# A graph network kernel on one core: a second quad of message gates computed in the first attention phase, with fewer VectorE instructions in both attention phases

## The chip, the cores and the metric

The kernel runs on one core of one Trainium2 chip. TensorE, VectorE, ScalarE, GpSimd and SyncE each run their own instruction stream in order and wait for one another on semaphores; DMA queues move data. The metric is the device time of one execution in microseconds.

## What is computed

A feature matrix x (12500 nodes, 256 columns) goes through two layers of graph attention and one layer of gated messages over the same 200000 edges, which are sorted by target node (`dst`).

```python
def gat_conv(h, src, dst, W, al, ar, residual):     # 4 heads of 64
    feat = (h @ W).reshape(N, H, D)
    e = leaky_relu(el[src] + er[dst], 0.2)
    ex = exp(e - segment_max(e, dst)[dst])
    a = ex / segment_sum(ex, dst)[dst]
    rst = segment_sum(feat[src] * a[:, :, None], dst)
    ...
# message layer, attr is (200000, 64)
gate = sigmoid(silu(attr @ W1 + b1) @ W2 + b2)       # 256 columns for each edge
aggr = segment_sum(gate * h[src], dst)
upd = silu(concat([h, aggr]) @ U1 + c1) @ U2 + c2
```

The gates need only the edge attributes and the weights of the message layer; they depend on neither attention layer.

## The kernel before

**Turns and visits.** The edges are cut into blocks of 128. A "visit" is one block of edges against one tile of 128 target nodes; a turn of each loop handles U = 16 visits, and each loop has NI = 104 turns, written two by two (p = 0 and 1 are the two buffers). Four visits are a quad (QUAD = 4). The tables of visits are made at the start. Then come three long loops: `attend` for layer 1, `attend` for layer 2, and `pass_messages`. Shorter stages (projections, renewal of the nodes, the last linear layers) lie around them.

**Attention turn i.** GpSimd issues 16 indirect DMAs (L1171), each of which gathers 128 source rows of 260 numbers into `G`; they are for turn i + 2, and before every second one it waits until TensorE has summed two more visits of turn i (`summed`). ScalarE multiplies the rows of visits 0 to 11 by their weights (L1313), VectorE those of visits 12 to 15 (L1411). TensorE sums each visit with a one-hot matrix (`sums`, L1220) into one of four PSUM banks, and VectorE adds each bank to the node accumulator `acc` (`add`, L1427). The first visit of a turn also scales the old accumulator by `keep` (L1423, four instructions). Between these, the generators `prepare` on TensorE and VectorE make the softmax weights of turn i + 1, one step after each of the visits listed in `after`:

```python
after = {5, 6, 7, 9, 11, 15}                                    # TensorE
after, hot_after = {0, 4, 5, 6, 8, 10, 12, 14}, {1, 2, 3, 13}   # VectorE
```

The steps on VectorE are: `hotT`; the two scans over the turned logits; the carry; `er` and `low`; the scans from the right start; `diff`, on which ScalarE's two exponentials wait (`weights`, L1282 and L1283); `shrink`; `keep`. TensorE's last step, after visit 15, broadcasts `shrink` into PSUM for `keep` (L1211).

**Early gates.** In layer 2 alone, each attention turn also computes the gates of its first quad: TensorE turns the attributes (`gate_turn`, after visit 0), VectorE copies them (`gate_copy`, L1404, after visit 1), TensorE multiplies (`gate_first`, L1235, after visit 3), ScalarE takes silu (after visit 6), TensorE multiplies again (`gate_second`, after visits 8 and 10), ScalarE takes tanh (after visits 10 and 11), and SyncE stores 512 KB to DRAM. In layer 1 SyncE copies 480 KB of edge attributes per turn from the input to `M.attr`, DRAM to DRAM.

**Message turn i.** Quad 0 takes its gates from DRAM (`early`), quads 1 to 3 compute theirs: `turn` (L1735), a copy on VectorE (L1840), `first` (L1745), silu (L1798), `second` in two halves (L1758, L1760), tanh (L1805). VectorE weighs the gathered rows by the gates (`weigh`, L1852), two visits at a time, and makes the one-hot matrices (L1861); TensorE sums (L1768), VectorE adds (L1870). GpSimd gathers 16 blocks of 128 rows (L1714) for turn i + 2, each behind the sum of the same visit of turn i.

## Time and profile before

| | |
|---|---|
| median of 3 runs | 8424.54 us (8400.38 to 8435.15) |
| the profiled execution | 8438.46 us, its span 8436.7 us |
| attention loop of layer 1 | its first accumulation starts at 445.2 us |
| attention loop of layer 2 | 2877.3 us |
| message loop | first gates are applied at 5474.3 us |
| busy in the span | TensorE 78%, VectorE 69%, GpSimd 63%, ScalarE 51% |

How to read the rows further down. A stretch is given as its start and end and its length, then for TensorE's matmuls, its weight loads, VectorE, ScalarE and GpSimd the busy us (and instructions), then the clock that was granted to TensorE as a share of full speed, the mean busy share of the DMA engines, and GB/s. A timeline row is start, duration in us, engine, line, operation, output <- inputs, shape, count, and in brackets the idle time before it and what ended that. A group row has count | busy us, mean ns of one | idle us before them and its releasers. A row of one line's instructions has count, shortest/median/longest ns, first and last start. "issue" is idle time in which the engine waited for nothing that the profile shows. An fp32 matmul shows as two records.

### The profile page before, as it was taken

The page shows a single profiled execution, that of the slowest core. Times are in us where ns is not written, and L with a number is a line of the kernel's source. Part 1 is how long each engine was busy: PE and PEld are TensorE (multiplying, and loading weights), DVE is VectorE, ACT ScalarE, POOL GpSimd, SP SyncE. Part 2 cuts the span into 40 slices and gives each one's busy share as a digit, 9 for nine tenths or more (in the row PEclk, how much of TensorE's full clock was granted, in tenths as well). Part 3 has the DMA queues.
Part 4 walks back from the last instruction along what each step waited for, and adds up shares of the span by engine and source line. Part 5 has one row for each costly group of instructions (what it writes and reads, how often), then busy time and mean ns, then how long its engine had stood idle before and what let it go on. Part 6 is the DMA issues. An engine that isn't in the chain of part 4 may idle for free. (4 is left out here: it accounts for less than half of the span.)

```text
span 8436.7 us, 163589 instructions
## 1 busy us (share of the span) xinstructions
PE 6571.9 (78%) x31396; PEld 4607.8 (55%) x31397; DVE 5832.4 (69%) x16875; ACT 4308.1 (51%) x14006; POOL 5350.7 (63%) x5301
## 2 busy tenths in 40 slices
PE   0578787887777588888888883099999999999989
PEld 0444444444444455555555552077777777777778
DVE  4577777777777677787777777766666666666633
ACT  0455555555554477777778875433333333333322
POOL 1277777777774577777777773266666666666620
PEclk9866767667777788988888896599999999999999
DMA  3455555555554455555555556544444444444433
GB/s 61 136 147 153 150 152 151 153 151 153 152 150 144 143 154 154 155 154 153 155 153 155 156 152 176 170 122 120 124 120 124 121 124 121 124 121 123 121 109 109
DMA packets 783293, 1173.56 MB, mean 139 GB/s; under 512 B 455137, under 2 KB 544658, under 8 KB 781540
## 3 DMA queue, kind: packets, MB, share of 16 engines
q0 software_dynamic: 266736, 753.44, 32.4%
q1 hardware_dynamic: 516420, 419.47, 16.9%
q8 instruction: 19, 0.31, 0.0%
q14 instruction: 38, 0.31, 0.0%
q10 hardware_dynamic: 80, 0.02, 0.0%
HBM read 1032.44 MB, written 192.74 MB: 145 GB/s over the span
## 5 line engine op out<-in xcount | busy, mean ns | idle before, releaser
L1171 POOL DMA_INDIRECT attend_G<-table,attend_index x3392 | 3412.7, 1006 | 1198.2 <-issue 871.7
L1220 PE MATMUL attend_psP<-attend_G,attend_hot 128*128 128x260 f32 x6656 | 2603.2, 511 | 357.1 <-DVE all_acc L1427 135.7
L1313 ACT ACTIVATE attend_G<-attend_G 128x64 f32<-128x64 f32 x9984 | 2427.1, 336 | 6.8
L1714 POOL DMA_INDIRECT messages_G<-h,messages_index x1696 | 1783.5, 1052 | 856.3 <-PE messages_psP L1768 439.6
L1220 PEld LDWEIGHTS attend_psP<-attend_G,attend_hot 128*128 128x128 f32 x6656 | 1379.1, 238 | 974.9 <-DVE all_acc L1427 394.8
L1427 DVE TENSOR_TENSOR all_acc<-all_acc,attend_psP 128x260 f32 x3120 | 1307.3, 419 | 180.4 <-PE attend_psP L1220 68.6
L1760 PE MATMUL messages_psG<-messages_W,messages_hidden 128*128 128x256 f32 x4992 | 1251.9, 380 | 0.0
L1760 PEld LDWEIGHTS messages_psG<-messages_W,messages_hidden 128*128 128x128 f32 x4992 | 855.0, 191 | 163.9 <-issue 0.3
L1805 ACT ACTIVATE messages_gate<-messages_psG 128x512 f32<-128x512 f32 x624 | 372.6, 597 | 1056.9 <-PE messages_psG L1760 1056.9
L1852 DVE SCALAR_TENSOR_TENSOR messages_G<-messages_gate,messages_G 128x512 f32<-128x512 f32 x624 | 431.9, 692 | 634.7 <-ACT messages_gate L1805 633.2
L1870 DVE TENSOR_TENSOR all_acc<-all_acc,messages_psP 128x256 f32 x1664 | 696.5, 419 | 247.4 <-DVE messages_G L1852 85.7
L1768 PE MATMUL messages_psP<-messages_G,messages_hot 128*128 128x256 f32 x3328 | 865.1, 382 | 0.0
L1798 ACT ACTIVATE messages_hidden<-messages_psH,messages_b 128x256 f32<-128x256 f32 x1252 | 490.2, 475 | 665.6 <-PE messages_psH L1745 665.6
L1768 PEld LDWEIGHTS messages_psP<-messages_G,messages_hot 128*128 128x128 f32 x3328 | 615.6, 190 | 109.7 <-issue 34.5
L1282 ACT ACTIVATE attend_shrink<-attend_old 1x4 f32<-1x4 f32 x210 | 42.9, 204 | 1074.0 <-DVE attend_diff L1386 1067.7
L1333 DVE TENSOR_TENSOR attend_hot<-all_col,attend_local_c 128x512 f32<-128x512 f32 x840 | 573.9, 684 | 0.0
L1745 PE MATMUL messages_psH<-messages_rbfT,messages_W 64*128 64x256 f32 x2504 | 356.0, 403 | 155.2 <-DVE messages_rbfT L1840 155.2
L1248 PE MATMUL attend_psH<-attend_V,attend_hidden 128*128 128x256 f32 x1664 | 428.8, 388 | 0.0
L1235 PE MATMUL attend_psH<-attend_rbfT,attend_V 64*128 64x256 f32 x832 | 180.3, 573 | 270.2 <-DVE attend_rbfT L1404 209.4
L1758 PE MATMUL messages_psG<-messages_b_wide,messages_ones_wide 128*128 128x256 bf16 x1248 | 343.4, 275 | 48.2 <-ACT messages_hidden L1798 48.2
L1423 DVE SCALAR_TENSOR_TENSOR all_acc<-all_acc,attend_keep,attend_psP 128x65 f32 x832 | 178.6, 277 | 288.6 <-PE attend_psP L1220 288.6
L1745 PEld LDWEIGHTS messages_psH<-messages_rbfT,messages_W 64*128 64x128 f32 x2504 | 217.5, 186 | 278.8 <-issue 243.1
(253 smaller groups left out, 7759.8 us busy)
## 6 DMA issues: line engine op xcount, KB each, us to landing
attend_local_b<-local_row SPq DMA_DIRECT2D x212, 512.0 KB
attend_G<-table,attend_index POOLq DMA_INDIRECT x3392
gates<-attend_gate SPq DMA_DIRECT2D x106, 512.0 KB
messages_early<-gates SPq DMA_DIRECT2D x106, 512.0 KB
attr<-in_edge_attr_dram SPq DMA_DIRECT2D x104, 480.0 KB
messages_rbf<-attr SPq DMA_DIRECT2D x1272, 32.0 KB
messages_G<-h,messages_index POOLq DMA_INDIRECT x1696
table<-project_row POOLq DMA_DIRECT2D x48, 520.0 KB, 3.7
```

The source lines that it names most:

```text
L1171: pool.indirect_dma_start(G[:, p, u, :], None, M.table, bass.IndirectOffsetOnAxis(index[:, p, u:u + 1], 0))\
L1220: pe.matmul(psP[:, u % BANKS, 0:ROW], hot[:, p, u, :], G[:, p, u, :], start=True, stop=True).then_inc(summed, 1)
L1313: ins = act.activation(row, row, ACT.Copy, scale=G[:, p, u, h * HW + D:h * HW + HW])
L1333: dve.tensor_tensor(hot[:, p, part, :], K.col[:, :].unsqueeze(1).broadcast_to([P, U // 4, P]), local_c[:, p, part].unsqueeze(2).broadcast_ ...
L1427: ins = dve.tensor_tensor(s, s, psP[:, u % BANKS, 0:ROW], ALU.add)
L1714: pool.indirect_dma_start(G[:, p, u, :], None, M.h3, bass.IndirectOffsetOnAxis(index[:, p, u:u + 1], 0))\
L1745: mm = pe.matmul(psH[:, g, m * 2 * P:(m + 1) * 2 * P], W1[rows, m * P:m * P + P], rbfT[rows, :], start=True, stop=True)
L1760: mm = pe.matmul(out, hidden[:, slot, m, e:e + P], W2[:, m, :], start=False, stop=(m == 1))
L1768: pe.matmul(psP[:, c, k, :], hot[:, p, s * Q + v, :], G[:, p, s * Q + v, :], start=True, stop=True).then_inc(summed, 1)
L1798: ins = act.activation(hidden[:, s, m, n * 2 * P:(n + 1) * 2 * P], psH[:, n, m * 2 * P:(m + 1) * 2 * P], ACT.Silu, bias=b1[:, m:m + 1])
L1852: dve.scalar_tensor_tensor(G[:, p, u:u + 2, :], values, 1.0, G[:, p, u:u + 2, :], ALU.add, ALU.mult)\
L1870: dve.tensor_tensor(a, a, psP[:, c, v % 2, :], ALU.add).then_inc(added, 1)
```

## The change

1. `attend` takes the weights of the gates in both layers. Each layer computes one quad of gates in each turn: layer 1 quad 0, layer 2 quad 2 (`EARLY = (0, 2)`). The message loop reads both from DRAM (two tables of gates, 512 KB each per turn) and computes quads 1 and 3 alone (`LATER = (1, 3)`).
2. Layer 1 now needs the attributes in `M.attr` while they are still being copied. So four chunks of 512 KB and a rest of 3392 rows are copied ahead of its loop, and then each of the first 92 turns copies the chunk that is needed four turns later.
3. The chain of a quad of gates is spread over two turns: `gate_turn` after visit 13 and `gate_copy` after visit 14 of the turn before, `gate_first` after visit 1, silu after 3, `gate_second` after 6 and 8, tanh after 9 and 11.
4. On VectorE 11 instructions go from each attention turn: `keep` is now summed up in PSUM by three small matmuls from a table `taken` and from `shrink`, and VectorE only copies it; `shrink` needs no VectorE step; `carry`, `last` and a copy are gone; two `ends` become one; the four accumulations of visit 0 become one multiplication and one addition. One step of VectorE's `prepare` is gone while `after` stays, so `keep` is now taken after visit 12.
5. In the message loop TensorE puts each half of `second` behind a half of `sums`, VectorE adds before it weighs where the gates are computed, and SyncE loads the gather indices ahead of its waits for the other tables.

```diff
@@ attend, VectorE @@
-                dve.wait_ge(shrink_up, i + 1)
-                dve.tensor_copy(shrink[:, H:2 * H], goes_on[0:1, p, 0:1].broadcast_to([1, H]))
-                dve.tensor_scalar(shrink[:, 0:H], shrink[:, 0:H], goes_on[0:1, p, 0:1], None, ALU.mult).then_inc(shrunk_up, 1)
-                yield
-
-                link.run(dve.tensor_copy(first_n[:, :], hotT[:, 0, 0:1]))
                 dve.wait_ge(keep_in, i + 1)
-                dve.tensor_scalar(other[:, :], keep_p[:, H:2 * H], first_n[:, 0:1], -1.0, ALU.mult, ALU.mult)
-                link.run(dve.tensor_scalar(same[:, :], keep_p[:, 0:H], first_n[:, 0:1], None, ALU.mult))
-                dve.scalar_tensor_tensor(keep[:, p, :], other[:, :], 1.0, same[:, :], ALU.add, ALU.add).then_inc(keep_up, 1)
+                dve.tensor_copy(keep[:, p, :], keep_p).then_inc(keep_up, 1)
...
                 if u == 0:
-                    for h in range(H):
-                        s = acc[:, bass.ds(t * ROW + h * HW, HW)]
-                        ins = dve.scalar_tensor_tensor(s, s, keep[:, p, h:h + 1], psP[:, u % BANKS, h * HW:h * HW + HW],
-                                                       ALU.mult, ALU.add)
...
+                    dve.tensor_tensor(kept, kept, keep[:, p, :].unsqueeze(2).broadcast_to([P, H, HW]), ALU.mult).then_inc(scaled, 1)
+                    dve.wait_ge(scaled, i + 1)
+                s = acc[:, bass.ds(t * ROW, ROW)]
+                dve.tensor_tensor(s, s, psP[:, u % BANKS, 0:ROW], ALU.add).then_inc(added, 1)
...
-                        if gates is not None and u == 1:
-                            gate_copy(i)
+                        if u == 14:
+                            gate_copy(i + 1)
@@ attend, TensorE @@
-                hold(pe, shrunk_up, i + 1, passed_pe)
-                pe.matmul(keep_p, K.ones[:, :], shrink[:, :], start=True, stop=True).then_inc(keep_in, 1)
+                hold(pe, shrink_up, i + 1, passed_pe)
+                pe.wait_ge(hot_up, 4 * i + 1)
+                pe.matmul(keep_p, K.ones[:, :], K.every[0:1, 0:H], start=True, stop=False)
+                pe.matmul(keep_p, hot[0:1, p, 0, :], taken[:, p, :], start=False, stop=False)
+                pe.matmul(keep_p, hot[0:1, p, 0, :], shrink[:, :], start=False, stop=True).then_inc(keep_in, 1)
@@ pass_messages, TensorE @@
                         if n2:
                             turn(n2.number, n2.p, n2.s, n2.j)
-                        if n1:
-                            second(n1.number, 0, n1.slot)
                         pe.wait_ge(hot_up, q + 1)
                         sums(q, p, s, 0)
                         if n2:
                             first(n2.number)
                         if n1:
+                            second(n1.number, 0, n1.slot)
+                        sums(q, p, s, 1)
+                        if n1:
                             second(n1.number, 1, n1.slot)
-                        sums(q, p, s, 1)
```

How the order of instructions moves is shown at three places.

VectorE, the end of an attention turn, from the addition of visit 12 to that of visit 15; before:

```order
L1427 TENSOR_TENSOR all_acc<-all_acc,attend_psP 128x260
L1390 COPY attend_shrink<-attend_goes_on 1x4
L1391 TENSOR_SCALAR attend_shrink<-attend_shrink,attend_goes_on 1x4
...
L1427 TENSOR_TENSOR all_acc<-all_acc,attend_psP 128x260
L1333 TENSOR_TENSOR attend_hot<-all_col,attend_local_c 128x512
...
L1427 TENSOR_TENSOR all_acc<-all_acc,attend_psP 128x260
L1394 CAST attend_first_n<-attend_hotT 128x1
...
L1396 TENSOR_SCALAR attend_other<-attend_psE,attend_first_n 128x4
L1397 TENSOR_SCALAR attend_same<-attend_psE,attend_first_n 128x4
...
L1398 SCALAR_TENSOR_TENSOR attend_keep<-attend_other,attend_same 128x4
...
L1427 TENSOR_TENSOR all_acc<-all_acc,attend_psP 128x260
```

And now:

```order
L1441 TENSOR_TENSOR all_acc<-all_acc,attend_psP 128x260
L1414 COPY attend_keep<-attend_psE 128x4
...
L1441 TENSOR_TENSOR all_acc<-all_acc,attend_psP 128x260
L1361 TENSOR_TENSOR attend_hot<-all_col,attend_local_c 128x512
...
L1441 TENSOR_TENSOR all_acc<-all_acc,attend_psP 128x260
L1420 COPY attend_rbfT<-attend_psH 128x256
...
L1441 TENSOR_TENSOR all_acc<-all_acc,attend_psP 128x260
```

`keep` moved from behind visit 14 to behind visit 12 and is one copy, the `shrink` step is gone, the one-hot step (`attend_hot`) stands behind `keep`, and the copy for the gates of the next turn stands behind visit 14.

TensorE, the start of an attention turn with gates, from visit 0 on; before (each `attend_psP` row is the sum of one visit):

```order
L1220 MATMUL attend_psP<-attend_G,attend_hot 128x260
...
L1227 MATMUL attend_psH<-all_ident,attend_rbf 128x128 x2
...
L1220 MATMUL attend_psP<-attend_G,attend_hot 128x260
...
L1220 MATMUL attend_psP<-attend_G,attend_hot 128x260
...
L1220 MATMUL attend_psP<-attend_G,attend_hot 128x260
...
L1235 MATMUL attend_psH<-attend_rbfT,attend_V 128x256 x4
...
L1220 MATMUL attend_psP<-attend_G,attend_hot 128x260
```

And now:

```order
L1251 MATMUL attend_psP<-attend_G,attend_hot 128x260
...
L1251 MATMUL attend_psP<-attend_G,attend_hot 128x260
...
L1266 MATMUL attend_psH<-attend_rbfT,attend_V 128x256 x4
...
L1251 MATMUL attend_psP<-attend_G,attend_hot 128x260
...
L1251 MATMUL attend_psP<-attend_G,attend_hot 128x260
```

The turning of the attributes (`attend_psH<-all_ident,attend_rbf`) left this place for visit 13 of the turn before, and the multiplication of the turned attributes moved from behind visit 3 to behind visit 1.

TensorE in the message loop, one quad and the start of the next; before:

```order
L1768 MATMUL messages_psP<-messages_G,messages_hot 128x256 x2
...
L1745 MATMUL messages_psH<-messages_rbfT,messages_W 128x256 x4
L1758 MATMUL messages_psG<-messages_b_wide,messages_ones_wide 128x256
L1760 MATMUL messages_psG<-messages_W,messages_hidden 128x256 x2
L1758 MATMUL messages_psG<-messages_b_wide,messages_ones_wide 128x256
L1760 MATMUL messages_psG<-messages_W,messages_hidden 128x256 x2
...
L1768 MATMUL messages_psP<-messages_G,messages_hot 128x256 x2
L1735 MATMUL messages_psX<-all_ident,messages_rbf 128x128 x2
...
L1758 MATMUL messages_psG<-messages_b_wide,messages_ones_wide 128x256
L1760 MATMUL messages_psG<-messages_W,messages_hidden 128x256 x2
L1758 MATMUL messages_psG<-messages_b_wide,messages_ones_wide 128x256
L1760 MATMUL messages_psG<-messages_W,messages_hidden 128x256 x2
```

And now, quads 0 and 1 (quad 0 computes the gates of quad 1, and in quad 1 the attributes of quad 3 are turned):

```order
L1788 MATMUL messages_psP<-messages_G,messages_hot 128x256 x2
L1778 MATMUL messages_psG<-messages_b_wide,messages_ones_wide 128x256
L1780 MATMUL messages_psG<-messages_W,messages_hidden 128x256 x2
L1778 MATMUL messages_psG<-messages_b_wide,messages_ones_wide 128x256
L1780 MATMUL messages_psG<-messages_W,messages_hidden 128x256 x2
...
L1755 MATMUL messages_psX<-all_ident,messages_rbf 128x128 x2
...
L1788 MATMUL messages_psP<-messages_G,messages_hot 128x256 x2
...
L1765 MATMUL messages_psH<-messages_rbfT,messages_W 128x256 x4
...
L1788 MATMUL messages_psP<-messages_G,messages_hot 128x256 x2
...
L1788 MATMUL messages_psP<-messages_G,messages_hot 128x256 x2
```

Every second quad has no `messages_psG` rows left, and where they stand each half follows a pair of sums.

## Rows read from the trace of the kernel before

**Rows 1.** busy time of every engine in one stretch of each phase

```profile
1055.00:2000.00 945.00, 754.85 (x2569) 442.14 (x2567) 749.79 (x2614) 538.94 (x2250) 702.89 (x722) 0.70 0.54 152
4000.00:5000.00 1000.00, 813.92 (x4004) 543.53 (x4003) 790.73 (x2716) 795.00 (x2671) 740.62 (x736) 0.90 0.55 155
6000.00:7000.00 1000.00, 931.10 (x4916) 721.04 (x4917) 609.58 (x1248) 334.01 (x726) 679.87 (x646) 1.00 0.44 122
```

**Rows 2.** one line's instructions in each phase, from first to last

```profile
L1423 DVE SCALAR_TENSOR_TENSOR all_acc<-all_acc,attend_keep,attend_psP x416: 270/276/285, 445.2 to 2621.6; 128x65 f32 x139
L1423 DVE SCALAR_TENSOR_TENSOR all_acc<-all_acc,attend_keep,attend_psP x416: 271/276/285, 2877.3 to 5128.8; 128x65 f32 x139
L1852 DVE SCALAR_TENSOR_TENSOR messages_G<-messages_early,messages_G x210: 678/682/723, 5474.3 to 8059.9; 128x512 f32<-128x512 f32 x105
```

**Rows 3.** groups by line: the gathers in a stretch of each phase

```profile
L1171 POOL DMA_INDIRECT attend_G<-table,attend_index x1099 | 1072.2, 976 | 374.9 <-issue 290.6 <-PE attend_psP L1220 81.5 <-DMA attend_index<-src_col 2.7
L1171 POOL DMA_INDIRECT attend_G<-table,attend_index x1248 | 1258.9, 1009 | 441.9 <-issue 305.8 <-PE attend_psP L1220 133.1 <-DMA attend_index<-src_col 3.0
L1714 POOL DMA_INDIRECT messages_G<-h,messages_index x646 | 680.5, 1053 | 320.4 <-PE messages_psP L1768 167.7 <-issue 152.7
```

**Rows 4.** timeline of TensorE in the message phase

```profile
6503.42 0.38 PE L1735 MATMUL messages_psX<-all_ident,messages_rbf 128*128 128x128 f32 x2
6503.64 0.27 PE L1758 MATMUL messages_psG<-messages_b_wide,messages_ones_wide 128*128 128x256 bf16 x1
6506.54 1.14 PE L1745 MATMUL messages_psH<-messages_rbfT,messages_W 64*128 64x256 f32 x8
6509.57 1.03 PE L1768 MATMUL messages_psP<-messages_G,messages_hot 128*128 128x256 f32 x4
6510.44 0.27 PE L1758 MATMUL messages_psG<-messages_b_wide,messages_ones_wide 128*128 128x256 bf16 x1
6512.39 1.03 PE L1768 MATMUL messages_psP<-messages_G,messages_hot 128*128 128x256 f32 x4
```

**Rows 5.** timeline of GpSimd and VectorE in the message phase

```profile
6515.03 0.95 POOL L1714 DMA_INDIRECT messages_G<-h,messages_index  x1 [0.30 <-issue]
6518.97 0.68 DVE L1861 TENSOR_TENSOR messages_hot<-all_col,messages_local_c 128x512 f32<-128x512 f32 x1
6519.09 1.38 POOL L1714 DMA_INDIRECT messages_G<-h,messages_index  x1 [0.30 <-issue]
```

**Rows 6.** waits from 3300 to 5000 us, in attention phase 2

```profile
PE attend_psH L1235 <- DVE attend_rbfT L1404: 151.0, 55, 3.0
ACT attend_gate L1297 <- PE attend_psH L1248: 259.6, 156, 4.2
POOL attend_G L1171 <- PE attend_psP L1220: 133.1, 286, 2.7
```

**Rows 7.** timeline of VectorE and TensorE, attention phase 2

```profile
4013.40 0.14 DVE L1394 CAST attend_first_n<-attend_hotT 128x1 f32<-128x1 bf16 x1
4014.26 0.42 DVE L1427 TENSOR_TENSOR all_acc<-all_acc,attend_psP 128x260 f32 x1
4016.31 0.86 DVE L1423 SCALAR_TENSOR_TENSOR all_acc<-all_acc,attend_keep,attend_psP 128x65 f32 x4 [1.63 <-PE attend_psP L1220]
4019.08 1.98 PE L1235 MATMUL attend_psH<-attend_rbfT,attend_V 64*128 64x256 f32 x8 [2.92 <-DVE attend_rbfT L1404]
4033.07 0.70 PE L1220 MATMUL attend_psP<-attend_G,attend_hot 128*128 128x260 f32 x2 [0.24 <-DVE all_acc L1427]
4034.18 0.35 PE L1211 MATMUL attend_psE<-attend_shrink,all_ones 1*128 1x8 f32 x2 [0.40 <-DVE attend_shrink L1391]
```

**Rows 8.** timeline, first gather of each attention phase

```profile
391.33 1.03 POOL L1171 DMA_INDIRECT attend_G<-table,attend_index  x1 [9.91 <-DMA attend_index<-src_col]
2817.87 1.01 POOL L1171 DMA_INDIRECT attend_G<-table,attend_index  x1 [9.09 <-DMA attend_index<-src_col]
```

365 lines of the change are left out of this document (194 added, 171 removed).

## The prediction

> **What bounds the kernel now.** I began with the busy time by stretch [rows 1]. In the message phase TensorE is busy for 931.1 of 1000 us at the full granted clock (2.4 GHz), with VectorE at 61% and GpSimd at 68%: that phase hangs on TensorE. In the attention phases no engine stands out (TensorE 80% and 81%, VectorE 79% both times, GpSimd 74%), and the granted clock is 0.70 in phase 1, a mean over its two levels, and 0.90 in phase 2.
>
> Then the length of a turn, from the first and last start of an instruction that comes in each [rows 2]: phase 1 (2621.6 - 445.2) / 103 = 21.13 us, phase 2 (5128.8 - 2877.3) / 103 = 21.86 us, message phase (8059.9 - 5474.3) / 104 = 24.86 us, less about 1.4 us in all because the last start is that of a turn's second half: 24.84 us. The three loops are 7.0 of 8.4 ms.
>
> Third, the gathers [rows 3]. GpSimd's busy share hides its real limit: between two gathers lie 0.30 us even where nothing holds them up [rows 5], so a turn can't be shorter than 16 x (mean + 0.30). That is 16 x 1.276 = 20.42 us in phase 1, 16 x 1.309 = 20.94 us in phase 2, and 16 x 1.353 = 21.65 us in the message phase. So both attention phases already lie within 0.7 and 0.9 us of the pace of the gathers, and only the message phase has 3.2 us between the two. This floor decides what the change is worth.
>
> **The message loop.** One computed quad in three leaves TensorE. Its cost by the starts of the operations [rows 4]: turning 6503.42 to 6503.64, 0.22 us; `first` and the first half of `second` 6506.54 to 6509.57, 3.03 us; the other half 6510.44 to 6512.39, 1.95 us; together 5.20 us. If TensorE stayed the bound, with its idle 1.7 us a turn unchanged, a turn would be 24.84 - 5.20 = 19.64 us. That is below the gathers' floor, so the limit changes hands and GpSimd sets the turn.
>
> The floor itself moves a little. An undisturbed gather takes 0.95 us; the one that starts at 6519.09, while VectorE makes a one-hot matrix (6518.97), takes 1.38 [rows 5]. The mean of 1.053 is 0.10 us above 0.95, 1.65 us a turn, which I put down to the 12 long VectorE instructions of a turn (8 weighings, 4 one-hots); the change keeps all 12. Gathers fill 21.65 of 24.84 us now and will fill all of the turn, so they meet these more often: 1.65 / 0.87 = 1.9 us. With 16 x 1.25 = 20.0 us this makes 21.9 us. The bounds are 20.0 us (never met) and 22.9 us (as much again as 1.0 us of waiting for TensorE); 21.65 is the nearest row, and I take 21.9 because the gathers get denser. The term: (21.9 - 24.84) x 104 = **-306 us**. The second table of gates adds 512 KB a turn and takes off four loads of 32 KB; the DMA engines are busy for 44% there, 55% in the attention phases [rows 1], and the tables have half a turn to land, so that costs nothing as long as the gathers' landings aren't late. The gather indices are loaded earlier, which removes a wait that is hardly there.
>
> Here the Trainium skill speaks (SBUF — State Buffer, "Who interferes with whom"): a VectorE instruction with two SBUF inputs contends with a GpSimd instruction that reads SBUF, whereas the same list infers that `tensor_tensor` does not stall descriptor generation. By the second statement the one-hots would lengthen no gather. By this trace gathers beside them are longer (1.38 against 0.95 us).
>
> **The attention loops.** Phase 1 now gets what phase 2 had: its turn gains the gate work. ScalarE goes from 538.9 / 945 to 795.0 / 1000 of the time, 12.1 to 17.4 us a turn [rows 1, 2], still under 20.4; TensorE's extra matmuls come with a better clock, as phase 2 shows (0.90 with gates, 0.70 without). So the price of the gates by the rows is 21.86 - 21.13 = 0.73 us a turn at the old order, on a turn that then loses something:
> - The chain of the gates. In phase 2 TensorE waits 151.0 us in 78 turns, 1.9 us each, for VectorE's copy of the turned attributes [rows 6]; one such wait is 2.92 us [rows 7]. With the turning a turn ahead the copy is there. Bounds 0 and 1.9 us a turn; VectorE's additions are queued right behind, so I take half, 1.0 us. ScalarE's 3.3 us of waits before its tanh (259.6 / 78) lie on an engine with time to spare.
> - VectorE. The four instructions of `keep` take 0.86 us (4013.40 to 4014.26) [rows 7] and become one, a quarter of that: 0.65 us saved. Six other small ones go; at a quarter of the same row each 1.3 us is the upper bound, a third of it the lower, and I take 0.75. The four accumulations of visit 0 (0.86 us) become two instructions of the 0.42 us kind: nothing. Saved: 1.4 us.
> - A new wait. `keep` now stands behind visit 12, but TensorE's matmuls for it still stand behind visit 15, which needs the addition of visit 11. From there TensorE needs 0.70 us for the visit and 0.35 us for one to three small matmuls (4033.07 and 4034.18) [rows 7], 1.05 to 1.75 us, and VectorE arrives after one addition, 0.42 us. So it waits 0.6 to 1.3 us; I take 1.0. Behind it queue the addition of visit 13 and the one-hot that TensorE needs for the next turn. The net saving on VectorE is 0.4 us.
>
> So the work of a gated turn needs 21.86 - 1.0 - 0.4 = 20.5 us, and the gathers 20.4 to 20.9. Where two such cycles are equally long, neither is hit: in phase 1 before, a turn took 0.7 us more than its gathers' floor. Halfway between the floor (20.7) and that (21.4) I take 21.1 us for both phases, with bounds of 20.4 and 21.9. Phase 1: (21.1 - 21.13) x 103 = **-3 us**; phase 2: (21.1 - 21.86) x 103 = **-78 us**.
>
> **Ahead of phase 1.** From its first gather to its first addition phase 1 takes 445.2 - 391.33 = 53.9 us, phase 2, which prepares gates, 2877.3 - 2817.87 = 59.4 us [rows 2, 8]. So **+6 us**. The copies ahead (2.97 MB, 20 us at the 152 GB/s of [rows 1]) fit below that; if they didn't, up to 20 us more.
>
> **The sum.** -306 - 3 - 78 + 6 = -381 us, against the profiled execution's own 8438.5 us: 8057. That execution is 13.9 us above the median of the runs, so the forecast for the median is **8044 us**.
>
> **Rivals.**
> - *Attention at the gathers' floor* (20.7 us in both) and messages at 21.65: -41 - 42 - 26 us more, 7935 to 7990. For it: both cycles shorten. Against: the coupling seen in phase 1.
> - *Gated turns stay at 21.86 us.* The new wait eats what the order gives: +78 + 78 us, 8200. For it: VectorE is idle for only 21% of a turn, 4.6 us [rows 1], and 1.0 us of waiting is added on it.
> - *TensorE keeps the message phase.* With waits in it, the granted clock could drop as in phase 2 or 1. Its 17.9 us of work (23.13 - 5.20) would be 19.9 us at 0.90, no harm, but 22.4 at 0.80 and 25.6 at 0.70; with its 1.7 us of idle time 0.80 gives 24.1 us, 8275. Against: 17.9 of 21.9 us is 82% at full clock, more than phase 2's 81% at 0.90.
> - *Slower than before: the wait for `keep` closes a loop in both attention phases.* VectorE waits behind visit 12 for TensorE's visit 15, which waits for ScalarE's exponential, which in phase 1 now stands behind the tanh. The time is back at 8424 when both turns are at 22.9 us, that is when the wait costs 1.8 us more than I take; at 3 us more, 8660.
> - *No lengthened gathers.* By the skill's inference that `tensor_tensor` spares descriptor generation, and only then, the message turn would be 20.0 us: 8044 - 198 = 7846. The trace speaks against it.
> - *Nothing moves* because another queue bounds the message loop: I find none; the DMA engines are idle for half of it.
>
> **Chances.** Forecast (8000 to 8130) 0.59; attention at the floor 0.13; turns at 21.86 0.14; TensorE keeps the message phase 0.07; slower 0.04; no lengthening 0.03. Within 0.5% (42 us, about what a measurement of this kernel can tell from no change) only the milder forms of the third and fourth rival fall. Faster 0.94, same 0.02, slower 0.04. The range that holds 8 in 10, over the first rival up to the second: 7945 to 8205.
>
> **What would show it.** In the message phase: a turn near 21.9 us, gaps before gathers of 0.30 us nearly throughout, no wait of GpSimd for the sums, and TensorE or VectorE waiting for the gathers once a turn. In attention phase 1: granted clock near 0.9, ScalarE near 83%. In both: no wait for the copy of the turned attributes, and a wait of VectorE for `keep` near 1 us. I am wrong if the message loop runs faster than 20.0 or slower than 22.9 us a turn, or if the attention turns leave 20.4 to 21.9.

## The result and the profile after

The changed kernel takes 8658.5 us (median of 4 runs, 8606.5 to 8696.0) against 8429.9 us before (4 runs, 8400.4 to 8435.3): a ratio of 1.027, 95% interval 1.021 to 1.033. It is slower by 2.7%, where 8044 us was forecast, with a range of 7945 to 8205. The profiled execution took 8695.97 us (span 8694.3) and is the slowest of the four; the times of the four go with the granted clock: 8606 us at 0.896, 8649 at 0.888, 8668 at 0.885, 8696 at 0.879.

Busy time of PE, PEld, DVE, ACT and POOL in four stretches, then granted clock, DMA share and GB/s, to be held against [rows 1]:

```profile
500.00:1000.00 500.00, 394.97 (x1909) 259.00 (x1909) 334.73 (x1008) 362.17 (x1218) 341.23 (x336) 0.89 0.56 163
1500.00:2500.00 1000.00, 813.69 (x3552) 530.81 (x3552) 628.05 (x1874) 674.40 (x2265) 634.88 (x623) 0.80 0.52 151
3700.00:4700.00 1000.00, 789.34 (x3825) 517.27 (x3823) 672.56 (x2018) 725.75 (x2437) 682.87 (x673) 0.89 0.50 141
6500.00:7500.00 1000.00, 849.56 (x4247) 643.21 (x4245) 678.40 (x1385) 254.55 (x553) 757.47 (x742) 0.98 0.54 158
```

In attention phase 2 every engine is less busy than before: TensorE 79% instead of 81%, VectorE 67% instead of 79%, ScalarE 73% instead of 80%, GpSimd 68% instead of 74%. In phase 1 VectorE (63% instead of 79%) and GpSimd fell too; ScalarE rose from 57% to 67%, because it now has gates there, and TensorE is at 81% instead of 80%. No engine came near full; the turns got longer and emptier. In the message phase TensorE fell from 93% to 85% and GpSimd rose from 68% to 76%.

The one line that comes once in an attention turn, in each phase (compare [rows 2]), and the gathers of three stretches ([rows 3]):

```profile
L1438 DVE TENSOR_TENSOR all_acc<-all_acc,attend_keep x104: 428/428/499, 450.4 to 3028.8; 128x260 f32 x104
L1438 DVE TENSOR_TENSOR all_acc<-all_acc,attend_keep x104: 428/429/491, 3282.0 to 5735.8; 128x260 f32 x104
```

```profile
L1199 POOL DMA_INDIRECT attend_G<-table,attend_index x623 | 634.9, 1019 | 365.2 <-PE attend_psP L1251 216.4 <-issue 148.8
L1199 POOL DMA_INDIRECT attend_G<-table,attend_index x673 | 683.7, 1016 | 318.9 <-issue 174.0 <-PE attend_psP L1251 144.6 <-DMA attend_index<-src_col 0.3
L1734 POOL DMA_INDIRECT messages_G<-h,messages_index x742 | 759.2, 1023 | 242.8 <-issue 192.7 <-PE messages_psP L1788 50.2
```

A turn takes (3028.8 - 450.4) / 103 = 25.03 us in phase 1 and (5735.8 - 3282.0) / 103 = 23.82 us in phase 2, against 21.13 and 21.86 before. The gathers take 1.02 us each instead of 0.98 and 1.01, so their floor is 16 x 1.32 = 21.1 us, far below these turns. GpSimd now waits for the sums 217 us in 1000 (phase 1) and 145 us (phase 2). The message phase makes 742 gathers in 1000 us, 21.6 us a turn, where it made 646 before.

The whole, split at the first and last matmul `ends` of each attention phase (L1201 before, L1229 after; the last column is a kernel of the experiments):

| stretch, us | before | after | difference | forecast | silu_6 |
|---|---|---|---|---|---|
| up to the first `ends` | 436.4 | 441.8 | +5.4 | +6 | 444.1 |
| phase 1 | 2194.1 | 2600.0 | +405.9 | -3 | 2221.1 |
| between the phases | 238.0 | 231.7 | -6.3 | 0 | 235.3 |
| phase 2 | 2268.6 | 2472.9 | +204.3 | -78 | 2213.1 |
| all behind it | 3299.6 | 2947.9 | -351.7 | -306 | 2957.3 |
| span | 8436.7 | 8694.3 | +257.6 | -381 | 8070.9 |

So the message phase gave what was forecast and more. The two attention phases lost 610 us, where 81 were to be gained.

What waits in phase 2, from 3700 to 4700 us (sum in us, times, longest):

```profile
POOL attend_G L1199 <- PE attend_psP L1251: 144.6, 111, 4.2
DVE attend_around L1383 <- PE attend_psA L1229: 117.7, 42, 4.7
ACT attend_gate L1327 <- PE attend_psH L1279: 114.1, 84, 3.2
ACT attend_shrink L1312 <- DVE attend_diff L1410: 113.9, 42, 2.8
PE attend_psP L1251 <- ACT attend_G L1342: 108.1, 111, 1.6
```

Everyone waits for everyone: GpSimd for the sums, VectorE for the matmul `ends` (2.8 us a turn), ScalarE for gate_second and for VectorE's differences, TensorE for the rows that ScalarE weighs. That is the look of a loop of dependent steps in which no engine is full. The timelines of ScalarE and TensorE over the same turn show it (start, length in us, engine, line):

```profile
4207.46 0.20 ACT L1312 ACTIVATE attend_shrink<-attend_old 1x4 f32<-1x4 f32 x1 [2.71 <-DVE attend_diff L1410]
4207.91 3.93 ACT L1342 ACTIVATE attend_G<-attend_G 128x64 f32<-128x64 f32 x16
4211.85 1.28 ACT L1319 ACT_TABLE_LOAD   x1
4214.00 1.57 ACT L1319 ACTIVATE attend_hidden<-attend_psH,attend_b 128x256 f32<-128x256 f32 x4 [0.86 <-PE attend_psH L1266]
4215.44 5.84 ACT L1342 ACTIVATE attend_G<-attend_G 128x64 f32<-128x64 f32 x24
4223.63 0.60 ACT L1327 ACTIVATE attend_gate<-attend_psH 128x512 f32<-128x512 f32 x1 [2.34 <-PE attend_psH L1279]
```

```profile
4212.04 1.93 PE L1266 MATMUL attend_psH<-attend_rbfT,attend_V 64*128 64x256 f32 x8
4216.64 0.70 PE L1251 MATMUL attend_psP<-attend_G,attend_hot 128*128 128x260 f32 x2 [0.74 <-ACT attend_G L1342]
4217.59 0.70 PE L1251 MATMUL attend_psP<-attend_G,attend_hot 128*128 128x260 f32 x2 [0.26 <-ACT attend_G L1342]
4219.13 0.41 PE L1218 MATMUL attend_psA<-all_ident,attend_G 128*64 128x128 f32 x1 [0.84 <-issue]
```

ScalarE makes the exponential at 4207.46, weighs four visits (16 instructions, 3.93 us), loads a table (1.28), stands still for gate_first (0.86; TensorE makes it from 4212.04), makes the four silus (1.57), and only then weighs visit 4. TensorE's sums of visits 4 and 5 wait for these rows (4216.64, 4217.59), and the transpose of `el` (4219.13), with which the softmax of the next turn begins, is queued behind the sums of visit 5. From there `ends`, `start`, `top` and VectorE's scans follow one another up to the next exponential. **The loop is: exponential, weighed rows of visits 0 to 5, sums, transpose, scans, exponential.** The 3.7 us of table load, wait and silus are in it, since the change put them in front of visits 4 and 5. In the kernel before, ScalarE weighed seven visits first (28 instructions), and the silus' wait of 1.59 us held up only the visits behind them:

```profile
4011.40 6.80 ACT L1313 ACTIVATE attend_G<-attend_G 128x64 f32<-128x64 f32 x28
4021.09 1.57 ACT L1289 ACTIVATE attend_hidden<-attend_psH,attend_b 128x256 f32<-128x256 f32 x4 [1.59 <-PE attend_psH L1235]
```

### The profile page after: what moved, and what is told of

It is laid out like the page before. It is cut to its first block and busy times, and to the rows that moved or that the text cites. A ratio compares the mean times of both kernels' runs of the same rounds, so it can differ in the third digit from the quotient of the medians.

```text
span 8694.3 us, 162614 instructions
## 1 busy us (share of the span) xinstructions
PE 6547.2 (75%) x32240; PEld 4597.1 (53%) x32241; DVE 5602.1 (64%) x14588; ACT 4572.4 (53%) x14214; POOL 5325.9 (61%) x5301
## 5 line engine op out<-in xcount | busy, mean ns | idle before, releaser
L1251 PE MATMUL attend_psP<-attend_G,attend_hot 128*128 128x260 f32 x6656 | 2348.8, 460 | 739.1 <-ACT attend_G L1342 556.7
L1251 PEld LDWEIGHTS attend_psP<-attend_G,attend_hot 128*128 128x128 f32 x6656 | 1216.0, 212 | 1317.3 <-DVE all_acc L1441 998.8
L1279 PE MATMUL attend_psH<-attend_V,attend_hidden 128*128 128x256 f32 x3328 | 1003.5, 436 | 0.0
L1780 PE MATMUL messages_psG<-messages_W,messages_hidden 128*128 128x256 f32 x3328 | 849.2, 385 | 0.0
L1279 PEld LDWEIGHTS attend_psH<-attend_V,attend_hidden 128*128 128x128 f32 x3328 | 678.6, 227 | 208.1 <-issue 73.7
L1780 PEld LDWEIGHTS messages_psG<-messages_W,messages_hidden 128*128 128x128 f32 x3328 | 578.5, 194 | 135.2 <-issue 5.8
L1818 ACT ACTIVATE messages_hidden<-messages_psH,messages_b 128x256 f32<-128x256 f32 x836 | 327.4, 474 | 574.5 <-PE messages_psH L1765 574.4
L1327 ACT ACTIVATE attend_gate<-attend_psH 128x512 f32<-128x512 f32 x416 | 248.4, 597 | 659.2 <-PE attend_psH L1279 659.2
L1319 ACT ACTIVATE attend_hidden<-attend_psH,attend_b 128x256 f32<-128x256 f32 x832 | 325.8, 474 | 246.5 <-PE attend_psH L1266 246.3
L1266 PE MATMUL attend_psH<-attend_rbfT,attend_V 64*128 64x256 f32 x1664 | 411.5, 643 | 0.0
```

The source lines that it names most:

```text
L1251: pe.matmul(psP[:, u % BANKS, 0:ROW], hot[:, p, u, :], G[:, p, u, :], start=True, stop=True).then_inc(summed, 1)
L1266: mm = pe.matmul(psH[:, n, m * 2 * P:(m + 1) * 2 * P], V1[rows, m * P:m * P + P], rbfT[rows, :], start=True, stop=True)
L1279: mm = pe.matmul(out, hidden[:, m, e:e + P], V2[:, m, :], start=False, stop=(m == 1))
L1780: mm = pe.matmul(out, hidden[:, slot, m, e:e + P], W2[:, m, :], start=False, stop=(m == 1))
L1818: ins = act.activation(hidden[:, s, m, n * 2 * P:(n + 1) * 2 * P], psH[:, n, m * 2 * P:(m + 1) * 2 * P], ACT.Silu, bias=b1[:, m:m + 1])
```

## The experiments

Each time is a median of 4 executions, beside the kernel before with 8421 to 8434 us in these comparisons; the ratios are to it, with 95% intervals. The places that matter, by the visit behind which they stand: in the changed kernel gate_first 1, silus 3, gate_second 6 and 8, tanh 9 and 11, `keep` 12; before gate_first 3, silus 6, gate_second 8 and 10, tanh 10 and 11, `keep` 14.

**seconds_back.** My first theory took VectorE's wait for `ends` as the cause, since gate_second now stands ahead of that matmul.

```diff
-                        if u in (6, 8):
-                            gate_second(i, (u - 6) // 2)
+                        if u in (8, 10):
+                            gate_second(i, 0 if u == 8 else 1)
...
-                        if u in (9, 11):
+                        if u in (10, 11):
```

> The changed kernel with one thing put back: TensorE's two halves of gate_second stand after the sums of visits 8 and 10 again (6 and 8 in the changed kernel), ScalarE's tanh after 10 and 11. Chain theory: in the changed kernel the first half of gate_second (3.5 us at the low clock, 2 us at the high) stands between the transpose of el and the matmul `ends`, for which VectorE stands still 4.6 us; from the transpose to the exponential it takes 13.5 us in phase 1 and 12.1 us in phase 2, against 11.6 and 10.7 before, and this stretch lies in a closed loop that sets the turn. Put back, it should be 10.7 to 11.5 again, turns 22.3 (phase 2) and near 23 (phase 1), time 8200 to 8350 us, VectorE's wait for `ends` under 1 us. Rival 1 (the silus behind ScalarE's visit 3 delay the weighed rows): turns stay at 23.7 and 25 us, 8600 to 8700 us. Rival 2 (`keep` behind visit 12 closes a loop, the slower case of the prediction): the same, 8600 to 8700.

Measured: 8820.9 us (8814 to 8826), ratio 1.046 (1.045 to 1.048): slower even than the changed kernel. The theory fell. It lies above every range expected, the rivals' 8600 to 8700 too. From the transpose to the exponential a turn of phase 2 takes 12.6 us, no less than the 12.0 after: `ends` comes 0.9 us earlier, but then the two halves stand ahead of `start` and `top`, and the silus' delay stays. VectorE's wait for `ends` fell from 2.8 to 1.9 us a turn, not to under 1 us.

**old_places.** Also gate_first 3 and silus 6.

```diff
-                        if u == 1:
+                        if u == 3:
                             gate_first(i)
...
-                        if u == 3:
+                        if u == 6:
                             silus(i)
```

> As seconds_back, and also gate_first after the sums of visit 3 (1 in the changed kernel) and the silus after ScalarE's visit 6 (3): all places inside the turn are the old ones, only the turning and the copy of the attributes stay a turn ahead. Chain theory: little beyond seconds_back, turns of 21.6 to 22.3 us in both phases, 8080 to 8250 us. Silu theory: all of the loss is recovered here and none in seconds_back. Keep theory: 8600 to 8700 still.

Measured: 8260.1 us (8252 to 8270), 0.980 (0.978 to 0.982). All of the loss of seconds_back and more comes back with these two lines, as the silu theory says; the chain theory's range is missed by 10 us only, so first_1 and silu_6 have to tell the two apart.

**seconds_early.** gate_second behind visits 3 and 4, tanh behind 5 and 7.

```diff
-                        if u in (6, 8):
-                            gate_second(i, (u - 6) // 2)
+                        if u in (3, 4):
+                            gate_second(i, 0 if u == 3 else 1)
...
-                        if u in (9, 11):
-                            tanh(i, p, j, (u - 9) // 2)
+                        if u in (5, 7):
+                            tanh(i, p, j, 0 if u == 5 else 1)
```

> The changed kernel with gate_second after the sums of visits 3 and 4 and the tanh after ScalarE's visits 5 and 7: all of the gates' work stands ahead of the transpose of el, where TensorE waits for ScalarE's weighed rows anyway. Chain theory: from the transpose to the exponential under 10.5 us; what it costs ahead of the transpose is partly covered by TensorE's 1.0 to 1.6 us waits for ScalarE. Turns of 21 to 22.5 us, 8050 to 8250 us, no slower than seconds_back. Silu theory: slower than the changed kernel, since TensorE now also waits for the silus: over 8700 us.

Measured: 8595.9 us (8585 to 8605), 1.019 (1.017 to 1.021). The stretch from the transpose to the exponential fell to 9.8 us as expected; the other one, where the added work was to be partly covered, rose from 11.7 to 14.1 us. It is the sum of both that counts. Both theories' numbers were off.

**one_turn.** old_places with the turning and the copy inside the same turn.

```diff
-            gate_turn(0, 0, 0)
...
+                        if u == 0:
+                            gate_turn(i, p, j)
...
-                        if u == 13:
-                            gate_turn(i + 1, 1 - p, j + p)
...
-                        if u == 14:
-                            gate_copy(i + 1)
+                        if u == 1:
+                            gate_copy(i)
```

> As old_places, and the turning and copying of the attributes inside the same turn again (after visits 0 and 1), so that against the kernel before only the instructions saved on VectorE, the gates in phase 1 and the message phase differ. By the step of the prediction (the wait for the copy is worth 1.0 us a turn): 208 us slower than old_places in all. If that wait lay outside the loop: within 50 us of old_places. VectorE's savings alone are then seen in phase 2 against 21.86 us a turn: 0.4 us by the prediction.

Measured: 8344.9 us (8341 to 8358), 0.990 (0.989 to 0.992). The turning ahead is worth 85 us, 0.4 us a turn, where I had taken 1.0, so neither expectation (208 us, or within 50) was met. The turn of phase 2 is 22.47 us, longer than before (21.81 by the same line), so something among VectorE's edits cost 0.7 us: see one_turn_keep_14.

**keep_14.** The changed kernel with `keep` back behind visit 14.

```diff
-            after, hot_after = {0, 4, 5, 6, 8, 10, 12, 14}, {1, 2, 3, 13}
+            after, hot_after = {0, 4, 5, 6, 8, 10, 14}, {1, 2, 3, 13}
```

> The changed kernel with one thing put back: VectorE copies `keep` after its visit 14 again instead of after 12, so that the fourth one-hot (after visit 13) no longer waits behind the copy for TensorE's matmuls of visit 15. In the changed kernel the sums of visit 0 start 3.3 us after the exponential, 0.2 us after that one-hot, though their rows are weighed after 1.4 us. Keep theory (the slower case of the prediction, in part): the sums of visit 0, gate_first, the silus and the rows weighed behind them all come 1.0 us earlier, so the turns are 22.7 and 24.5 us and the time is 8400 to 8500 us. Silu theory alone (the silus behind ScalarE's visit 3 cost what they cost wherever visit 0 starts): within 50 us of the changed kernel, 8600 to 8700 us.

Measured: 8595.2 us (8591 to 8596), 1.019 (1.017 to 1.021): 63 us less than the changed kernel's median, and 11 us less than its fastest run. Its turn of phase 2 is 23.85 us against 23.78, so nothing was gained there; in phase 1 it is 23.87 against 25.00 in the profiled run. There the granted clock stays at 0.86, where that run's goes from 0.89 down to 0.80, and as long as it is 0.89 the turn is 23.85 us as well. The clock, and not the place of `keep` by itself, goes with this difference. `keep` is not what closes the loop.

**first_1.** seconds_back with silus 6, gate_first still behind visit 1.

```diff
-                        if u == 3:
+                        if u == 6:
                             silus(i)
```

> As seconds_back, with the silus after ScalarE's visit 6 (old place) but gate_first still after the sums of visit 1. It splits what old_places put back beyond seconds_back (8821 against 8260 us). Silu theory: the rows of visits 4 and 5, for which the transpose of el waits in TensorE's queue, stand behind a table load, a wait and four silus in seconds_back; here they don't, so the time is that of old_places or less, 8180 to 8280 us. Rival, gate_first at visit 1 is what delays the sums of visits 2 to 5: 8500 us or more.

Measured: 8238.9 us (8228 to 8240), 0.977 (0.975 to 0.978). Against seconds_back (8821) one number differs, and it is worth 582 us. gate_first at visit 1 costs nothing (8260 us with it behind visit 3, in old_places).

**fill_before_ends** and **fill_behind_start.** Do such loops bind in the kernel before, too? Eight matmuls in each turn of phase 1 that nothing reads; their only use is to take TensorE's time (n is 7 in the first and 10 in the second):

```diff
+                        if gates is None and u == n:
+                            for k in range(8):
+                                pe.matmul(fill[:, :], K.ident[:, :], K.ident[:, :], start=True, stop=True)
```

> The kernel before, with eight more matmuls of 128x128 on TensorE in each turn of attention phase 1, into a bank that nothing reads, after the sums of visit 7, ahead of the matmul `ends`: an estimate from the 1.03 us of four 128x260 says about 1.7 us at the high and 3.4 us at the low clock. TensorE was busy for 80% there, and idle for 4 us a turn. Loop theory (from the transpose of el to the exponential each step waits for the one before, and this stretch closes a loop with the rows weighed behind the exponential): the turn of phase 1 goes up by 1.5 to 3 us, the time to 8580 to 8740 us. Prediction's view (the gathers set the turn, 0.7 us below it): up by no more than 1 us a turn, 8430 to 8530.

> As fill_before_ends, the same eight matmuls, but after the sums of visit 10, between the matmul `start` and the transpose `top`, where VectorE has 1.7 us of scans to do in the meantime. Loop theory: part of it is covered, 0.3 to 1.5 us a turn, 8450 to 8580 us, less than fill_before_ends. If it is only the amount of TensorE work that counts: the same time as fill_before_ends.

Measured: 8705.4 us (8695 to 8715), 1.032 (1.030 to 1.034), and 8616.0 us (8602 to 8631), 1.022 (1.020 to 1.024). The turn of phase 1 went from 21.10 to 23.77 and 22.96 us; phase 2 and the rest stayed (21.83 and 21.78 us; 3298 and 3297 us behind it). The fill itself in the first:

```profile
2016.35 3.62 PE L1277 MATMUL attend_fill<-all_ident 128*128 128x128 f32 x16
2019.90 0.27 PE L1203 MATMUL attend_psA<-attend_ends,all_head_of 64*4 64x32 f32 x2
```

The fill takes 3.5 us a turn on average there, and 2.7 came out in the turn, though TensorE was 80% busy and the gathers' floor is 0.7 us away. In the second it takes 2.9 us, and 1.9 came out. Both are net figures: the granted clock rose from 0.70 to 0.76 (1055 to 2000 us), so more of TensorE's other matmuls ran at full speed. The loop theory's ranges hold for the first and, by a little, not for the second (1.9 us a turn, 0.3 to 1.5 expected): less is covered behind `start` than I took.

**silu_6.** The changed kernel with one number back (3 to 6, the diff of first_1).

> The changed kernel with a single thing put back: ScalarE's four silus stand after its visit 6 again (3 in the changed kernel); gate_first stays after the sums of visit 1, gate_second after 6 and 8, the tanh after 9 and 11. Theory of the queue (the transpose of el stands behind the sums of visit 5, these need the rows that ScalarE weighs, and the silus with their table load and their wait for gate_first lie in front of them): from the exponential to the transpose 9.5 us instead of 11.7, from the transpose to the exponential no more than 12, turn of phase 2 21.2 to 21.8 us, time 8120 to 8260 us. First theory, now doubted (gate_second ahead of `ends` is the cause): at most 1 us a turn better than the changed kernel, 8450 us or more.

Measured: 8074.4 us (8073 to 8080), 0.959 (0.957 to 0.960): the fastest of all, 584 us below the changed kernel (532 below its fastest run), 4.1% below the one before, and 46 us under the range expected. A turn at the same time on ScalarE:

```profile
4200.43 0.20 ACT L1312 ACTIVATE attend_shrink<-attend_old 1x4 f32<-1x4 f32 x1 [2.71 <-DVE attend_diff L1410]
4200.88 6.79 ACT L1342 ACTIVATE attend_G<-attend_G 128x64 f32<-128x64 f32 x28
4207.69 1.28 ACT L1319 ACT_TABLE_LOAD   x1
4208.98 1.57 ACT L1319 ACTIVATE attend_hidden<-attend_psH,attend_b 128x256 f32<-128x256 f32 x4
```

Seven visits are weighed straight behind the exponential, and the silus find gate_first done: no wait. Two rows of waits and the stretch from 3700 to 4700 us:

```profile
PE attend_psA L1218 <- DMA attend_G<-table,attend_index: 37.5, 37, 2.8
PE attend_psP L1251 <- ACT attend_G L1342: 74.4, 47, 1.6
3700.00:4700.00 1000.00, 823.43 (x4263) 566.40 (x4263) 742.99 (x2246) 804.47 (x2715) 750.02 (x749) 0.92 0.56 157
```

In 37 of 47 turns the transpose of `el` now waits for its gathers. They take 1.00 us each, so their floor is 16 x 1.30 = 20.8 us, and the turns are 21.36 and 21.28 us: the coupling that the prediction took, 21.1. Against first_1 (8239 us) only gate_second (6 and 8 instead of 8 and 10) and tanh (9 instead of 10) differ, so this move is worth 165 us. Between the changed kernel and seconds_back it is worth 162 us. My first theory had blamed a part of the change that gains.

**silu_6_keep_14.** Both edits.

> silu_6 and `keep` after VectorE's visit 14 again. keep_14 was faster than the changed kernel by 63 us, nearly all of it in phase 1, where the granted clock was 0.86 instead of 0.80. If `keep` after 12 delays the sums of visit 0 and these lie in the loop: 50 to 150 us faster than silu_6. If the difference came with the clock alone: within 40 us of silu_6.

Measured: 8139.7 us (8137 to 8145), 0.966 (0.965 to 0.968): 65 us slower than silu_6. Neither expectation; with the silus in a good place `keep` after 12 is the better one.

**before_silu_3.** The suspected edit alone, in the kernel before:

```diff
-                            if u == 6:
+                            if u == 3:
                                 silus(i)
```

> The kernel before with the one suspected edit and nothing else: ScalarE's silus after visit 3 instead of 6, in attention phase 2, the only one with gates there. Theory of the queue: ScalarE then waits for gate_first (whose matmuls stand behind VectorE's copy) before it weighs visit 4, so its waits of 4.35 us a turn grow by 2 to 4 us, and phase 2 by 200 to 420 us: 8630 to 8850 us, phase 1 and the message phase unchanged. If the place of the silus didn't matter: 8430.

Measured: 9090.5 us (9084 to 9095), 1.079 (1.077 to 1.081), beyond the expectation. The turn of phase 2 is 28.20 us instead of 21.81; phase 1 (21.02 us) and all behind phase 2 (3300.5 us) did not move.

```profile
4216.28 3.93 ACT L1313 ACTIVATE attend_G<-attend_G 128x64 f32<-128x64 f32 x16
4220.23 1.28 ACT L1289 ACT_TABLE_LOAD   x1
4226.08 1.57 ACT L1289 ACTIVATE attend_hidden<-attend_psH,attend_b 128x256 f32<-128x256 f32 x4 [4.57 <-PE attend_psH L1235]
```

There gate_first stands behind the sums of visit 3 and behind VectorE's copy, so the silus wait 4.57 us for it, with visits 4 and 5 behind them. The wait is larger than in the changed kernel (0.86), and so is the loss.

**copies_ahead.** silu_6 with every copy of the attributes ahead of phase 1 (one execution).

```diff
-        CHUNK, AHEAD = U * P, 4
+        CHUNK, AHEAD = U * P, S.E // (U * P)
...
-                COPIES = (S.E // CHUNK - AHEAD) // 2
...
+                COPIES = 0
```

> silu_6 with all 100 copies of the attributes (512 KB each) ahead of attention phase 1, none inside its loop. The time of the whole is not the point (the copies are exposed, 52 MB at about 150 GB/s, some 350 us more). The turn of phase 1 is: with the old places it was 22.5 to 22.7 us against 21.9 in phase 2, with the same instructions. If the copies inside the loop cause this, the turn of phase 1 falls to that of phase 2 within 0.2 us; if it is the clock or the data, it stays 0.6 us or more above.

Measured: 8218.2 us. The turn of phase 1 is 21.34 us against 21.36: the copies inside the loop cost nothing there. In old_places and first_1 a turn takes 22.6 us in phase 1 against 21.9 and 21.7 in phase 2. This run can't say whether the copies cause that, because silu_6 has no such gap between its phases (21.36 and 21.28). In one_turn_keep_14 (22.74 against 21.24) 37.2 of 1000 us are GpSimd's waits for its indices, 0.8 us a turn, and the clock is 0.88 to 0.90 against 0.91. The cause of the gap stays open.

**silu_5 and silu_4.** The edge of the theory: visits 4 and 5 are the last that the transpose stands behind.

> The changed kernel with ScalarE's silus after visit 5. Theory of the queue: all rows that the transpose of el stands behind (visits up to 5) are weighed ahead of the silus, so nothing is lost against silu_6: 8040 to 8110 us. If each visit that the silus move ahead costs alike (658 - 74 = 584 us over three places): 8270 us.

> The changed kernel with ScalarE's silus after visit 4. Theory of the queue: the rows of visit 5 come behind the table load and the silus. From the exponential: 0.45 us, five visits of 0.98, the load 1.28, the silus 1.57, visit 5 0.98, then 0.26 to the sums, 0.70 for them and 0.84 to the transpose: 11.0 us, where silu_6 has 10.05, so about 1 us a turn in 208 turns, 8200 to 8300 us. The wait for gate_first (0.9 to 1.1 us a turn in the changed kernel) should be gone. If that wait alone is the loss: 8074, as silu_6. If each visit costs alike: 8460 us.

Measured: 8100.6 us (8090 to 8108), 0.961 (0.960 to 0.963), and 8276.5 us (8272 to 8279), 0.982 (0.981 to 0.984). So places 6, 5, 4, 3 give 8074, 8101, 8277 and 8658 us: nearly flat down to 5, then a step for the first row that the transpose needs, and a larger one at 3, where the wait for gate_first joins. In silu_4 the transpose comes 11.03 us behind the exponential, 11.0 by the sum above; only part of the wait was gone (17.2 us in 1000, 0.4 us a turn, where I had expected none).

**one_turn_keep_14.** one_turn with `keep` behind visit 14, for VectorE's instructions by themselves.

> one_turn with `keep` copied after VectorE's visit 14, as in the kernel before, so that in phase 2 only VectorE's fewer instructions and the two more matmuls for `keep` differ from it (turn 21.81 us before, 22.47 in one_turn). If the place of `keep` is the loss (VectorE stands still for TensorE's matmuls, and its one-hot comes later): turn of phase 2 21.2 to 21.8 us, time 8130 to 8270 us. If the place is neutral and the instructions themselves or the clock lose: turn 22.3 to 22.6, within 40 us of one_turn (8345).

Measured: 8222.9 us (8212 to 8237), 0.977 (0.976 to 0.979). Phase 2 now takes 21.24 us a turn, 0.57 less than before: that is what the saved instructions give. `keep` after 12 takes 1.2 us a turn away again in this arrangement.

The two halves of the loop in phase 2, in us, means over 14 to 18 turns read from the timelines of TensorE and ScalarE (4000 to 4400 or 4200 to 4600 us; so few turns can differ from the mean of the phase by 0.2 us, as in silu_6):

| kernel | exponential to transpose | to `ends` | to `start` | to `top` | to exponential | turn |
|---|---|---|---|---|---|---|
| before | 11.2 | 2.3 | 3.4 | 3.2 | 1.8 | 21.9 |
| after | 11.7 | 4.5 | 3.2 | 1.9 | 2.4 | 23.7 |
| seconds_back | 12.1 | 3.6 | 3.9 | 3.3 | 1.9 | 24.7 |
| seconds_early | 14.1 | 2.2 | 1.2 | 3.9 | 2.5 | 23.9 |
| first_1 | 9.5 | 3.4 | 3.6 | 3.2 | 1.9 | 21.6 |
| silu_4 | 11.0 | 3.7 | 3.2 | 1.9 | 2.5 | 22.3 |
| silu_6 | 10.1 | 3.9 | 3.2 | 1.9 | 2.4 | 21.5 |
| before_silu_3 | 14.6 | 3.7 | 4.9 | 3.2 | 1.7 | 28.2 |

## Why the prediction was wrong

**The step that failed** is the one under "The chain of the gates": of ScalarE's waits before its tanh it says that they "lie on an engine with time to spare", and the silus' move from visit 6 to visit 3, a line of the diff, has no term in the sum at all. ScalarE was 80% busy, so I took its order for free. But the next visits' rows stand behind whatever it waits for, and through TensorE's queue the next softmax does. The priced part was TensorE's wait for the copy; the unpriced part cost 584 us, by silu_6, and 614 us lie between forecast and result.

Behind it lies a wrong picture of the bound. I had two limits for an attention turn, the gathers' floor and "the work of a gated turn", and took the second from a turn's length, without asking which steps it consists of. The table shows that before, too, it was a loop of dependent steps (11.2 + 10.7 us in phase 2), and the first fill shows that of time put into it about three quarters come out in the turn (2.7 of 3.5 us).

In the timeline of the changed kernel the silus' 0.86 us of waiting hold up the rows behind them (4215.44), which wait for nothing else; in before_silu_3 it is 4.57 us. The Trainium skill (PSUM — Partial Sum Buffer, "Engine vs sequencer instructions") states this as a rule: ScalarE, VectorE and GpSimd take their instructions strictly first in, first out, and matmuls start in program order. The trace agrees.

**The rest of the sum came out near, in part by luck.** silu_6 took 8074 us against the 8044 forecast, but the attention turns did not get there by the terms of the sum. In phase 2 a turn went from 21.81 us to 22.47 with VectorE's edits (one_turn), to 21.87 with the turning ahead (old_places), to 21.68 with gate_first behind visit 1 (first_1), and to 21.28 with gate_second and tanh moved (silu_6). So the two savings that the sum priced at 1.4 us a turn gave nothing in all, and the whole gain came from moved places that have no term in it, as the silus have none. In phase 1, too, that last move took the turn from 22.56 to 21.36. Term by term:
- *Message phase*, -306 us forecast: -352 in the changed kernel, -342 in silu_6. The limit changed hands as said: GpSimd's gaps are 0.30 us (192.7 of 242.8 us are "issue"), and it waits for the sums 50 us in 1000, 170 before. The size was off by 0.3 us a turn: the gathers were not lengthened more often when they got denser. Of 645 gathers in 1000 us, 233 took over 1.05 us before; of 741 in the changed kernel, 184 did, and their mean is 1.023 us instead of 1.053.
- *No lengthened gathers*: the mean is 1.023 us against 0.95 for an undisturbed one, and a turn 21.6 us and not 20.0. The inference of the Trainium skill (SBUF — State Buffer, "Who interferes with whom") that `tensor_tensor` spares descriptor generation is not borne out by this trace either. In the changed kernel (6500 to 7500 us) the 101 gathers beside which VectorE only adds take 0.945 us each, and the 80 beside which it adds and makes a one-hot matrix, a `tensor_tensor` with two SBUF inputs, take 1.092 us. Before (6000 to 7000 us) it was 0.946 us for 156 and 1.363 us for 41.
- *TensorE keeps the message phase*: no. Its clock is 0.98 there, at 85% busy.
- *Ahead of phase 1*: +6 forecast, +5.4 measured.
- *VectorE's savings*: 1.4 us less 1.0 for the new wait, net 0.4. The wait is 209.2 us in 210 times, 1.0 us each, as taken. With `keep` behind visit 14 the saving is 0.57 us a turn (one_turn_keep_14), where 1.4 was taken for the instructions; with `keep` behind visit 12, as in one_turn, it is a loss of 0.66. What `keep` after 12 costs depends on the arrangement: 1.2 us a turn in phase 2 of one_turn, while in silu_6 it gains 0.2 us (phase 2, 21.51 to 21.28) to 0.45 us (phase 1, 21.81 to 21.36).
- *The copy of the turned attributes*: 1.0 us forecast, 0.4 measured (one_turn against old_places).
- *Attention turns of 21.1*: with the silus in place 21.36 and 21.28.
- *Granted clock near 0.9 in phase 1*: 0.89 at first, then 0.80 (below).

**The slower rival** had the right shape, a closed loop that passes through ScalarE's exponential, and the wrong link: putting `keep` back gave 63 us between the medians (keep_14), where the changed kernel's own runs lie 90 us apart, and not the 600 us that are missing. Its chance of 0.04 came from the cost of that link, and no other was looked for. My first theory behind the result went wrong in the same way: it took the longest single wait (4.7 us, VectorE for `ends`) for the cause, where seconds_back, in which it fell to 2.2 us at most, is slower.

## What to carry to other kernels

Before an edit to an order, follow one turn's critical loop step by step from an instruction back to itself; what is moved into it is paid for in large part (2.7 of 3.5 us and 1.9 of 2.9 us in the two fills), also on an engine with idle time. In a queue, ask of each moved instruction what it may wait for and which rows or results stand behind it: here four silus in front of two visits' rows cost 584 us against silus behind them. When no engine is full and each waits for another, look for the place where the delay enters, by moving one line at a time; the longest wait is often only where it shows.

## What the runs showed of the hardware

The granted clock can change within a phase while the instructions stay the same. In phase 1 of the changed kernel the turn is 23.85 us at a granted clock of 0.89 (500 to 1000 us) and 25.6 us at 0.80 (1500 to 2500 us). In one turn of the latter stretch both levels stand side by side. Matmuls of one shape (two, as four records) take 1.92 us at 1.2 GHz in the first half of gate_second, behind TensorE's waits for weighed rows, and 1.03 us at 2.4 GHz in its second half. In a turn of phase 2, at 0.89, the last pair of the first half already takes 1.03 us (third row):

```profile
2012.72 1.92 PE L1279 MATMUL attend_psH<-attend_V,attend_hidden 128*128 128x256 f32 x4
2018.55 1.03 PE L1279 MATMUL attend_psH<-attend_V,attend_hidden 128*128 128x256 f32 x4
4222.50 1.03 PE L1279 MATMUL attend_psH<-attend_V,attend_hidden 128*128 128x256 f32 x4
```

So more of a turn's matmuls run at half speed, and the turn is 1.75 us longer. Whether the slower clock makes the turn longer or the longer waits make the clock slower is not shown; no run turned one level into the other.

A table load of ScalarE took 1.28 us and no more: in silu_6 the silus start at 4208.98, 0.01 us behind the load of 4207.69. The Trainium skill (ScalarE: Activation LUTs, "What ACT_TABLE_LOAD costs") gives 1283 ns for the load and 1380 ns of drain besides; the drain does not show here, neither there nor ahead of the load, which starts 0.02 us behind the last weighed row.

The copies that copies_ahead moved in front of phase 1 (48 MB) delayed it by 583.8 - 444.1 = 140 us, where I had expected 350 us from about 150 GB/s, the rate seen in the loops. From 440 to 560 us, with little else under way, the DMA engines moved 323 to 356 GB/s at a busy share of 0.98 to 1.02: the rate in the loops was what the loops asked for, not what the queues can do.
